# Four-layer graph network on one core: stacked query parts with one spreading product per chunk, and a landing wait on GpSimd

**Trace summary.** One profiled execution on the slowest core, in us unless ns is written; L12 is line 12 of the kernel. 1 busy time (PEld: TensorE's weight loads), 2 busy tenths in 40 slices (PEclk: granted clock), 3 DMA queues, 4 the chain that ended last, 5 costly groups with the idle time before them and its releaser, 6 DMA issues. The chain is left out here.

```text
span 2474.1 us, 48245 instructions
## 1 busy us (share of the span) xinstructions
PE 1696.8 (69%) x10046; PEld 1099.8 (44%) x10046; DVE 1533.1 (62%) x4662; ACT 944.2 (38%) x2812; POOL 1061.5 (43%) x1355
## 2 busy tenths in 40 slices
PE   1666666479988799999887465655555665556654
PEld 0111111146644465666554355545554555545553
DVE  8888888543355464333355466666666666666664
ACT  3888888433255443222111022222222222222223
POOL 3000000222244342001111677777777777777773
PEclk9999999999999899999999667677767667776666
DMA  2000000110111121010122544444444444444441
GB/s 71 0 0 0 0 0 0 35 38 24 33 38 43 46 58 42 28 33 28 43 80 86 167 121 135 134 133 134 135 134 133 134 133 134 135 134 133 133 122 49
DMA packets 149014, 189.14 MB, mean 76 GB/s; under 512 B 25812, under 2 KB 117333, under 8 KB 148949
## 3 DMA queue, kind: packets, MB, share of 16 engines
q0 software_dynamic: 38784, 105.96, 15.0%
q1 hardware_dynamic: 110164, 82.46, 10.7%
HBM read 163.28 MB, written 25.04 MB: 76 GB/s over the span
## 5 line engine op out<-in xcount | busy, mean ns | idle before, releaser
L1201 POOL DMA_INDIRECT counts<-keys_values,a_index x808 | 823.2, 1019 | 250.0 <-issue 245.8
L759 PE MATMUL z_bank<-y_parts,counts 128*128 128x384 bf16 x3750 | 675.8, 328 | 5.9 <-issue 5.9
L1279 PE MATMUL acc_bank<-counts 128*128 128x136 f32 x1616 | 359.1, 388 | 440.8 <-DVE counts L1395 393.1
L1279 PEld LDWEIGHTS acc_bank<-counts 128*128 128x128 f32 x1616 | 303.5, 272 | 486.5 <-DVE counts L1395 433.4
L759 PEld LDWEIGHTS z_bank<-y_parts,counts 128*128 (+1 forms) x3750 | 369.5, 99 | 239.6 <-issue 17.8
L476 PE MATMUL share_build<-right_build,left_build 128*128 128x300 bf16 x816 | 276.8, 443 | 128.8 <-DVE right_build L414 98.2
L1384 DVE TENSOR_TENSOR counts<-aq_bank,counts 128x512 f32<-128x512 f32 x202 | 139.7, 692 | 327.7 <-DMA counts<-keys_values,a_index 318.3
L1232 ACT ACTIVATE counts<-a_clipped 128x32 f32<-128x32 f32 x202 | 46.3, 229 | 771.0 <-DVE a_clipped L1400 771.0
L1266 PE MATMUL aq_bank<-counts 128*128 128x128 bf16 x2424 | 256.0, 282 | 19.1 <-DMA a_beta<-in_L_gnn_beta 15.8
L1266 PEld LDWEIGHTS aq_bank<-counts 128*128 128x128 bf16 x2424 | 231.7, 133 | 34.4 <-issue 18.3
L442 ACT ACTIVATE square_build<-iota_b_build,low_build 128x128 bf16<-128x128 bf16 x682 | 237.9, 387 | 2.2
(11 more groups left out here) (152 smaller groups left out, 1917.2 us busy)
## 6 DMA issues: line engine op xcount, KB each, us to landing
counts<-group_rel_rows SPq DMA_DIRECT2D x34, 768.0 KB, 4.9
counts<-keys_values,a_index POOLq DMA_INDIRECT x808, 2.8
self_term<-s_out SPq DMA_DIRECT2D x150, 64.0 KB, 1.6
s_in<-self_term SPq DMA_DIRECT2D x150, 64.0 KB, 1.9
residual<-x_in SPq DMA_DIRECT2D x75, 64.0 KB, 1.6
counts<-query_parts SPq DMA_DIRECT2D x34, 96.0 KB, 2.1
x_in<-in_x SPq DMA_DIRECT2D x50, 64.0 KB, 1.8
x_in<-residual SPq DMA_DIRECT2D x50, 64.0 KB, 1.9
```

The source lines that it names most:

```text
L759: ins = nc.tensor.matmul(z_bank[k.slot()][:, 0:YW], lhs, y3[(p - 1) % 2][:, s, :], start=s == 0, stop=s == NT - 1)
L1201: nc.gpsimd.indirect_dma_start(rows_kv[:, j, c, :], None, v.kv, bass.IndirectOffsetOnAxis(index[:, j, c:c + 1], 0)).then_inc(gathered[j], 16)
L1279: ins = nc.tensor.matmul(acc_bank[ga.slot()][:, 0:TW], pick[:, s2.slot(3), c, :], msg[:, s2.slot(3), c, :], start=j == 2 and c == 0, stop= ...
```

**Starting point.**

| | us |
|---|---|
| median of 3 runs | 2475.89 (2472.86 to 2477.97) |
| the profiled execution's own time | 2475.86 |
| span of the profile | 2474.1 |
| first and last start of a gather (L1201) | 1368.1 to 2436.1 |
| GpSimd busy in gathers (L1201), 808 of them | 823.2 |
| TensorE busy in spreading products (L1266), 2424 of them | 256.0 |

**Computes.**

```python
def _L3_gnn_ref(x, src, dst, Wq, bq, Wk, bk, Wv, bv, Wo, bo, gamma1, beta1, gamma2, beta2):
    ...
    Q = (x @ Wq + bq).reshape(n, H, DH)
    K = (x @ Wk + bk).reshape(n, H, DH)
    V = (x @ Wv + bv).reshape(n, H, DH)
    score = jnp.sum(K[src] * Q[dst], axis=-1) / np.sqrt(DH)
    score = jnp.exp(jnp.clip(score, -5.0, 5.0))
    wV = jax.ops.segment_sum(V[src] * score[..., None], dst, num_segments=n)
    z = jax.ops.segment_sum(score, dst, num_segments=n)
    attn = (wV / (z[..., None] + 0.001)).reshape(n, D)
    h = layer_norm(x + attn, gamma1, beta1)
    h = h + jax.nn.relu(layer_norm(h, gamma2, beta2) @ Wo + bo)
    return h
```

**Patch.** The three query parts no longer lie side by side on 128 partitions. For each 1024 edges (three such windows in a group) the three parts of 42 nodes are stacked on partitions 0 to 125, and the spreading matrix has a one in each of three rows for an edge, so one matmul over 126 partitions gives what three matmuls summed. A group's queries come by nine DMAs in place of one. The first stage also checks that no 1024 edges reach beyond 42 nodes, and the constant row of lane numbers is made in the attention stage. On GpSimd, at the first, third and fifth subgroup of each group, the gathers now wait until the gathers of the two subgroups before have landed.

```diff
+QW = 42
+QE = 8 * P
+QN = GE // QE
+QLAST = N - QW
...
-            chain.step(nc.gpsimd.iota(v.iota[:, :].bitcast(I32), [[1, P]], base=0, channel_multiplier=0))
-            chain.step(nc.gpsimd.tensor_copy(v.iota[:, :], v.iota[:, :].bitcast(I32)))
...
+            chain.step(nc.vector.tensor_scalar(fails, flat_rows[0], float(QW), None, ALU.is_ge))
+            chain.step(nc.vector.scalar_tensor_tensor(fails, flat_rows[1], float(PAD_DST), fails, ALU.is_lt, ALU.mult))
...
-            def load_queries(g, base):
+            def load_queries(g, bases_):
                 if g.c >= 2:
                     sp.wait_ge(q_done, (g - 1).value(GS))
                     sp.sem_inc(held, 1)
-                sp.dma_start(queries[:, g.slot(), :], v.query_parts[bass.ds(base, P), :]).then_inc(q_ld[g.slot()], 16)
+                for n, base in enumerate(bases_):
+                    for i in range(PARTS):
+                        sp.dma_start(queries[i * QW:i * QW + QW, g.slot(), n, :],
+                                     v.query_parts[bass.ds(base, QW), i * D:i * D + D]).then_inc(q_ld[g.slot()], 16)
...
         @block.gpsimd
         def _(pool):
+            nc.gpsimd.iota(iota[:, :].bitcast(I32), [[1, P]], base=0, channel_multiplier=0).then_inc(consts, 1)
+            pool.wait_ge(consts, 1)
+            nc.gpsimd.tensor_copy(iota[:, :], iota[:, :].bitcast(I32)).then_inc(consts, 1)
...
                     (s + 1).count(pool, index_ready, held)
                     (s - (RG - 1)).count(pool, msg_done, held)
+                    if j % 2 == 0 and (s.k is not None or s.c):
+                        for back in (1, 2):
+                            old = s - back
+                            turn = (old.c // RG + 1) * 16 * GC
+                            pool.wait_ge(gathered[(j - back) % RG], turn if s.k is None else s.k * (PAIR // RG * 16 * GC) + turn)
+                            pool.sem_inc(held, 1)
                     for c in range(GC):
                         nc.gpsimd.indirect_dma_start(rows_kv[:, j, c, :], None, v.kv,
                                                      bass.IndirectOffsetOnAxis(index[:, j, c:c + 1], 0)).then_inc(gathered[j], 16)
...
                     for c in range(GC):
-                        for i in range(PARTS):
-                            ins = nc.tensor.matmul(q_bank[s.slot()][:, c * P:c * P + P],
-                                                   spread[:, g.slot(), (j * GC + c) * P:(j * GC + c) * P + P],
-                                                   queries[:, g.slot(), i * D:i * D + D], start=i == 0, stop=i == PARTS - 1)
+                        ins = nc.tensor.matmul(q_bank[s.slot()][:, c * P:c * P + P],
+                                               spread[0:PARTS * QW, g.slot(), (j * GC + c) * P:(j * GC + c) * P + P],
+                                               queries[0:PARTS * QW, g.slot(), j * QN // GS, :], start=True, stop=True)
```

More of the change, by code:

```diff
@@ L198, in program @@
         v.bases = ctx.enter_context(nc.sbuf_tensor("group_bases", [1, LEAD + NG + 4], I32))
-        v.iota = ctx.enter_context(nc.sbuf_tensor("iota_f", [P, P], F32))
         v.lane = ctx.enter_context(nc.sbuf_tensor("lane_f", [P, 1], F32))
+        v.query_bases = ctx.enter_context(nc.sbuf_tensor("query_bases", [1, QN * (NG + 3)], I32))
         counts = ctx.enter_context(nc.sbuf_tensor("counts", [P, NT * NA + D], BF16))
@@ L293, in build_counts @@
         col_rel = col_base[:, :].bitcast(F32)
-        base_row = sb("group_first", [1, LEAD + NG + 4], I32)
-        gap = sb("gap", [1, NG])
-        gap_flag = sb("gap_flag", [1, 2])
+        base_row = right[0:1, 0, 1, 0:2 * (LEAD + NG + 4)].bitcast(I32)
+        gap = right[0:1, 1, 0, 0:2 * NG].bitcast(F32)
+        gap_flag = right[0:1, 1, 1, 0:4].bitcast(F32)
+        query_row = right[0:1, 0, 0, 0:2 * QN * (NG + 3)].bitcast(I32)
         worst_row = src_low[0:1, 0:P].bitcast(F32)
@@ L322, in _ @@
                 sp.dma_start(flat[:, n, :], t["dst_flat"][shift:shift + P * NC].rearrange("(p i) -> p i", p=P)).then_inc(flat_in, 16)
-            sp.dma_start(row_base[:, :], t["chunk_first"].rearrange("(p g) -> p g", g=CR)).then_inc(bases_in, 16)
+            sp.dma_start(query_row[:, :], t["query_first"].rearrange("(a n) -> a n", a=1)).then_inc(bases_in, 16)
+            sp.dma_start(row_base[:, :], t["chunk_query_first"].rearrange("(p g) -> p g", g=CR)).then_inc(bases_in, 16)
             sp.dma_start(col_base[:, :], t["chunk_first"].partition_broadcast(P)).then_inc(bases_in, 16)
@@ L363, in _ @@
             chain.step(nc.vector.tensor_copy(low[:, :], src_low[:, :]))
-            dve.wait_ge(bases_in, 48)
-            chain.step(nc.vector.tensor_scalar(row_base[:, :], row_base[:, :], float(LASTBASE), None, ALU.min))
+            dve.wait_ge(bases_in, 64)
+            chain.step(nc.vector.tensor_scalar(row_base[:, :], row_base[:, :], float(QLAST), None, ALU.min))
+            chain.step(nc.vector.tensor_scalar(v.query_bases[:, :], query_row[:, :], float(QLAST), None, ALU.min))
             chain.step(nc.vector.tensor_scalar(col_base[:, :], col_base[:, :], float(LASTBASE), None, ALU.min))
@@ L376, in _ @@
             dve.wait_ge(rel_ready, 2)
+            dve.wait_ge(consts, 1)
+            fails, more = test[:, 0, :], test[:, 1, :]
+            flat_rows = [a[:, :, :].rearrange("p g e -> p (g e)") for a in (row_rel, dst_rows)]
+            chain.step(nc.vector.tensor_scalar(fails, flat_rows[0], float(QW), None, ALU.is_ge))
+            chain.step(nc.vector.scalar_tensor_tensor(fails, flat_rows[1], float(PAD_DST), fails, ALU.is_lt, ALU.mult))
             dve.wait_ge(starts_in, 16)
@@ L383, in _ @@
             dve.wait_ge(keys_ready, 1)
-            dve.wait_ge(consts, 1)
             dve.wait_ge(flat_in, 48)
             here, after, far = (flat[:, n, :] for n in range(3))
-            fails, more = test[:, 0, :], test[:, 1, :]
-            chain.step(nc.vector.tensor_tensor(fails, after, here, ALU.is_lt))
+            chain.step(nc.vector.tensor_tensor(more, after, here, ALU.is_lt))
+            chain.step(nc.vector.tensor_tensor(fails, fails, more, ALU.max))
             chain.step(nc.vector.tensor_tensor(more, far, here, ALU.is_equal))
@@ L1050, in attention @@
         prod = room.take("prod", [P, WIDE])
-        queries = room.take("queries", [P, 2, YW], BF16)
+        queries = room.take("queries", [P, 2, QN, D], BF16)
         shift = room.take("shift", [P, 2, P])
@@ L1066, in attention @@
         stat = sb("a_stat", [P, 2, 12])
+        iota = sb("a_iota", [P, P])
         eps = sb("a_eps", [P, 1])
+        query_lane, over = sb("a_query_lane", [P, 1]), sb("a_over", [P, 1])
         wo = sb("a_wo", [P, D])
@@ L1129, in bases @@
                     skip_runtime_bounds_check_because="bounded above by the min, below by the node numbers")
-                return regs
+                first = pair * 2 * QN + QN if k is None else k * (2 * QN) + (pair * 2 * QN + QN)
+                _, query_regs = nc.values_load_multi_w_load_instructions(
+                    v.query_bases[0:1, bass.ds(first, 2 * QN)], engines=(ENG.SP,), min_val=0, max_val=QLAST,
+                    skip_runtime_bounds_check_because="bounded above by the min, below by the node numbers")
+                return regs, query_regs
             def load_wide(g):
@@ L1156, in store, with turn @@
                 sp.dma_start(t["out"][bass.ds(base, P), :], res[:, g.slot(), :]).then_inc(out_st, 16)
-            def turn(g, regs, i):
+            def turn(g, both, i):
+                regs, query_regs = both
                 if group(g + 1):
                     load_wide(g + 1)
-                    load_queries(g + 1, regs[i + 3])
+                    load_queries(g + 1, query_regs[i * QN:i * QN + QN])
                 if group(g):
@@ L1170, in _ @@
             load_wide(Num(0))
-            load_queries(Num(0), regs[2])
+            _, first_bases = nc.values_load_multi_w_load_instructions(
+                v.query_bases[0:1, 0:QN], engines=(ENG.SP,), min_val=0, max_val=QLAST,
+                skip_runtime_bounds_check_because="bounded above by the min, below by the node numbers")
+            load_queries(Num(0), first_bases)
             sp.dma_start(wo[:, :], t["L3_gnn_Wo"]).then_inc(w_ld, 16)
@@ L1219, in _ @@
                 stage_index(Num(j), j)
-            act.wait_ge(consts, 3)
+            act.wait_ge(consts, 5)
             act.wait_ge(w_ld, 96)
@@ L1254, in _ @@
         def _(pe):
-            pe.wait_ge(consts, 3)
+            pe.wait_ge(consts, 5)
             pe.wait_ge(w_ld, 96)
@@ L1261, in step @@
                         (g + 1).count(pe, spread_ready)
-                        g.landed(pe, q_ld)
+                        pe.wait_ge(q_ld[g.slot()], (g.c // 2 + 1) * 16 * QN * PARTS if g.k is None else
+                                   g.k * (16 * QN * PARTS) + (g.c // 2 + 1) * 16 * QN * PARTS)
                     (s - 1).count(pe, prod_done)
                     for c in range(GC):
```

(21 more changed lines are left out.)

**Outcome.** Run time went up by 11.1%.

The kernel became slower: 2747.45 us median (2745.92 to 2750.32) against 2472.43 us (2469.86 to 2477.97) for the kernel before on the same chip, a ratio of 1.1108 (95% interval 1.1095 to 1.1120). The forecast was slower, 2640 us with a range of 2590 to 2685 us; the direction held, the time lies above the range.

The account below looks back on a forecast made before the run. The prediction took GpSimd issuing gathers to bound the attention stage, and summed 2476 + 165 (waits) + 5 (check and constant) + 15 (slower landings) - 20 (shorter gathers) to about 2640 us, range 2590 to 2685.

Parts of the forecast that it names:

- what bounds the stage: Attention stage: GpSimd issuing 808 gathers, 946 ns median each with 0.30 us of issue time before each, sets the pace.
- the two thirds of the spreading products: TensorE, attention stage: products cut from 2424 to 808, some 170 of 256.0 us, off the path, counted as nothing.
- The eight more small loads per group: Sync queue, query loads of each group: off the path, counted as nothing.
- the wait is exposed, at 100 places: GpSimd at 100 subgroups: it must wait for the gather just issued, which lands 2.8 us (median) after issue.
- the price of one wait: GpSimd's landing wait: each adds about 1.65 us, from 2.94 us to VectorE's start against 1.25 us; 165 us in all.
- what a drained queue gives back: GpSimd's gathers: a drained queue may make them shorter, at most 62 us back; 20 us counted.
- a full queue: Gathers' 0.30 us of issue, 245.8 us in all, is a full queue's cost; draining gives near 2365 us; faster 0.07.
- late landings: Gathers' landings slower while the wide index rows are loaded: may add 10 to 30 us; 15 in the sum.
- the start of the gathers: Ahead of the gathers: the new check and the constant made there add about 5 us, a guess.

**Why the forecast had the direction right and the size wrong.**

**The main cause.** The kernel is 271.9 us longer because GpSimd, which sets the pace of the attention stage with back-to-back gathers, now stops 100 times until the gather that it has just issued has landed: 279.2 us of idle time that ended with a landing, where these gathers had 0.30 us before them. With this wait alone added to the kernel before, the time was 2742.12 us; with the wait alone taken out of the change, it was 2472.69 us against 2471.23 us before. The wait is the loss, to within some 4 us.

**Right: what bounds the stage.** The forecast took the pace from the gathers (808 of them, 946 ns median, 0.30 us between them) and counted nothing for the two thirds of the spreading products (the one-hot products on TensorE that carry the queries to the edges) that the change takes away. The products fell from 256.0 to 121.1 us, and without the wait the time did not move (ratio 1.0008, 0.9999 to 1.0018). TensorE was waiting for VectorE, and VectorE for landings, as the page before shows for the aggregating product and for VectorE's first product:

```profile
L1279 PE MATMUL acc_bank<-counts 128*128 128x136 f32 x1616 | 359.1, 388 | 440.8 <-DVE counts L1395 393.1
...
L1384 DVE TENSOR_TENSOR counts<-aq_bank,counts 128x512 f32<-128x512 f32 x202 | 139.7, 692 | 327.7 <-DMA counts<-keys_values,a_index 318.3
```

The eight more small loads per group cost nothing either, as forecast.

**Right: the wait is exposed, at 100 places.** The forecast said that each wait is for a gather issued just before and lasts until its landing, 2.8 us after its start; after the change the median is still 2.8 us.

**Wrong: the price of one wait, the step that failed.** The forecast took 1.65 us for each of the 100 waits, 165 us in all. It read the end of the pause from VectorE, which started 2.94 us after the gather's start, took off the 1.25 us after which the next gather started anyway (the two differ by 1.69 us, not 1.65), and assumed that GpSimd would go on as fast. GpSimd goes on later: in the trace after the change VectorE started 2.88 us after the start of the awaited gather, and GpSimd's next gather 3.66 us after it, behind 0.14 us of semaphore instructions and 0.76 us in which nothing is shown to be awaited. In each of the 67 pauses for which the trace records the landing, the gather starts 0.89 us after it. Half of the pauses last 2.72 us or less, so a wait adds 2.42 us, not 1.65: 77 us of the miss.

The Trainium skill, page "DMA: Bandwidth & Descriptors", section "Anatomy of one DMA — SWDGE (gpsimd) path", puts a fixed cost of about 2.0 us on such a transfer, most of it the confirmation of the write. From the start of a gather to its landing 2.8 us pass here, 1.85 of them behind the end of its instruction (0.95 us): the size agrees roughly, and no run splits it further. The same section gives the dispatch by the sequencer as about 50 ns. No run here shows how much of the 0.76 us is dispatch; the whole 0.76 us is what a wait has to be priced by.

The restart could be read before the change. The first gather of the stage has no other ahead of it; it waits for the first of ScalarE's five index instructions (line 1216). In the kernel before (line 93 is the helper of the waits, here from 1366 to 1368.2 us):

```profile
1366.90 0.20 ACT L1216 ACTIVATE a_index<-a_src 128x4 int32<-128x4 int32 x1 [6.46 <-DMA a_src<-in_src_cols]
...
L93 POOLq EVENT_SEMAPHORE  x1: 17/17/17, 1367.1 to 1367.1; - x1
...
1368.08 1.22 POOL L1201 DMA_INDIRECT counts<-keys_values,a_index  x1 [4.19 <-ACT a_index L1216]
```

ScalarE's instruction ends at 1367.10, GpSimd's wait is passed at 1367.1, and the gather starts 0.98 us after the awaited event. That is a restart of an idle GpSimd, on the engine that the wait would stop, and it was the row to price the wait by. An estimate from these rows: 2.8 us to the landing and 0.98 us of restart, less the 1.25 us between starts, are 2.53 us a wait, some 250 us in all, where 100 times 2.42 us were paid.

**Wrong: what a drained queue gives back.** The forecast counted 20 us for shorter gathers; they became longer, 823.2 to 833.7 us, and their shortest went only from 942 to 940 ns. That is 31 us of the miss. The gather behind a pause lasts long, 1.33 us in the median, where the others last 0.95. The traces point away from a full queue: the long gathers are those that start while VectorE makes the comparison that builds `pick`. Before there were 179 of these, 1.22 us in the median, and they held 48 of the 62 us over the shortest gather out of which the forecast hoped to win its 20; after there are 180, 1.30 us in the median, and 89 of them stand behind a pause, since the same landing lets VectorE and GpSimd go. All other gathers last 0.95 us in the median in both. No run moved the comparison, so that it is the cause is not shown.

**Small terms.** The terms beside these nearly cancel: the pauses beyond their median add 7 us where 15 us were counted for late landings, the start of the gathers moved by 3.2 us where 5 were counted, and eight gaps of about 1.5 us ahead of a later gather add some 10 us that were not foreseen. In sum 77 + 31 - 8 - 2 + 10 = 108 us, where the distance from 2640 to 2747.45 is 107.

**The restart, tested.** With the wait moved behind the first of the four gathers, the kernel took 2625.41 us (one run): the pauses were still 1.48 us in the median, because the gather behind the wait started 3.63 us after the awaited one, and without a restart of about 0.9 us the time would have been near 2505 us. With the wait behind the second gather, where a gather starts 3.75 us after the awaited one in any case, it took 2480.2 us. Same waits, same landings: only what is left uncovered costs. What GpSimd does in the 0.76 us stays open; the trace shows no event in it.

**What to carry to other kernels.**

A wait on the engine that sets the pace costs the time from the awaited event to that engine's next useful start, less what it would have waited anyway; read the restart from a place where this same engine starts from idle, not from another engine that waits for the same event. A gap between back-to-back instructions is not the cost of a start: here 0.30 us show between gathers, where a start behind a wait takes 0.76 us. If such a wait is needed, put enough issued work between the awaited transfer and the wait: with two more gathers between them the loss fell from 275 us to some 9.

**What the runs showed of the hardware that was not expected.**

With the wait put behind the first gather of a subgroup, GpSimd's restart took 3.11 us in place of 0.76 us in every second turn of the loop; in the change as made a gap of about 1.5 us came ahead of the second gather behind the wait, at the same subgroups. The kernel without the wait has no gap there; that the time is also spent there and hidden, because the sequencer is ahead, is not shown. What takes it stays open. It is no load of instructions that the trace records: the queues for these moved nothing between 1535 and 2689 us in the change's trace, and the eight gaps lie from 1564 to 2675 us.

TensorE's granted clock fell with the number of products, hardly with the pauses. From 1500 to 2000 us it was 0.70 in the kernel before, 0.68 with the wait alone added to it, and 0.53 without the wait but with one spreading product per chunk (rows in this order; columns: window, length, busy us and count of PE, PEld, DVE, ACT and POOL, clock, DMA share, GB/s):

```profile
1500.00:2000.00 500.00, 292.75 (x2012) 261.04 (x2012) 338.27 (x817) 133.55 (x346) 385.18 (x378) 0.70 0.45 133
...
1500.00:2000.00 500.00, 248.96 (x1601) 222.31 (x1599) 271.92 (x658) 109.22 (x278) 314.12 (x304) 0.68 0.36 108
...
1500.00:2000.00 500.00, 268.25 (x1252) 232.91 (x1252) 337.24 (x814) 134.40 (x346) 384.54 (x380) 0.53 0.45 134
```

At 0.53 the clock is close to the lower of the two levels (1.2 of 2.4 GHz) for nearly all of the stretch; at 0.70 and 0.68 it lies between them. From the kernel before to the last of the three the mean aggregating product went from 388 to 442 ns, so about half of what the spreading products saved came back as slower products (359.1 to 425.5 us). Off the path, neither counts.
